# The last attention block and the first feed-forward block in another order

## The chip, the cores and the metric

One core of a Trainium2 chip runs the kernel. The metric is the device time of one execution in microseconds; the time of a kernel is the median of its runs.

## The reference

`x` is 2 x 4096 tokens of 512 float32 features. Six modulation vectors per batch come from a small vector `L0_c`. Then, cut to what matters:

```python
mod = (_silu(L0_c) @ L0_wmod).reshape(L0_c.shape[0], 6, 1, -1)
sa, ca, ga, sb, cb, gb = (mod[:, 0], mod[:, 1], mod[:, 2], mod[:, 3], mod[:, 4], mod[:, 5])
...
h = _layernorm(x) * (1 + ca) + sa
x = x + ga * attention(h)      # below
h = _layernorm(x) * (1 + cb) + sb
x = x + gb * (relu(h @ W1 + b1) @ W2 + b2)
```

`attention` mixes each token with the one before it, six times with different weights, and projects each mix with a 512 x 512 matrix (w, k, a, v, r, g). From w, k, a, v it makes a linear recurrence over time, multiplies by sigmoid(r), normalizes in 16 groups, multiplies by sigmoid(g) and projects with W_out. The feed-forward has 2048 hidden features. The two gates `ga`, `gb` are kept at least 0.25 in size.

## The kernel before, in words

**Blocks.** The tokens are 16 blocks of 512. All attention blocks run first, then all feed-forward blocks. Every float32 matrix product is three TensorE matmuls on parts (`split_product`, L67 to L69): high by high, high by low, low by high. ScalarE makes a high part by a rounding copy (`weight_hi` L146, `hi_piece` L681), VectorE a low part by a subtraction (`weight_lo` L152, `lo_piece` L1064).

**An attention block on TensorE** is six projections of 48 matmuls, in the order w, k, a, v, r, g, with the output projection of the block before (`output`, 48 matmuls) between r and g. A projection takes four pieces (24 pieces in all; pieces 16 to 19 are r's, 20 to 23 g's). Piece n is mixed from ScalarE's scaled copy (`scale_prev`) and h (`mix_piece`, VectorE L1059), then split. `piece(i, n)` on VectorE is `mix_piece(n + 1)` and `lo_piece(n)`. `use_a`, `use_v`, `scan`, `use_r` on VectorE form the recurrence; `use_v` also frees the PSUM banks of projection v (`v_out`). `turn` transposes the result into `turned`; `group_sum`, `group_center`, `group_variance`, `group_scale`, `turn_back`, `gate_y`, `y_lo_chunk` are the group normalization and the gating. On ScalarE, `copy_output(j, s)` empties the two PSUM banks of the output projection: its quarters 2 and 3 wait for copies 0 and 1.

**The next block's rows.** `layer_norm_stats` on VectorE (L1034) leads to moments (six or nine tiny steps) and a power on GpSimd (`layer_norm_rstd`, L1472), to a normalization on ScalarE (`layer_norm`, L759), to four 32 x 32 transposes on VectorE (`turn_rows`, L1051), to sixteen 64 KB DMAs on SyncE that exchange the squares (`exchange_rows`, L431), and to the modulation on ScalarE (`modulated`, L751). In the last attention block the rows are those of feed-forward block 0: `x`, biased, plus the gated attention output of block 0 (`bias_first`, `join_first`). `split_h` then makes their high and low parts (L1316, L1318).

**A feed-forward block on TensorE** is 16 chunks j: `up(j)` (12 matmuls) and `down(j - 2)` (12 matmuls), at the end down(14) and down(15). Between them `relu` on ScalarE (L1747), `hidden_hi` on VectorE (L1824) and `hidden_lo` on GpSimd (L1899) form the hidden chunk's parts, named hid_hi(j) and hid_lo(j) here. The first feed-forward block also finishes the last attention block: each engine has a function `alongside(j)` that is called once in each chunk. It holds the group normalization, the splits of the remaining quarters of W1 and W2 (`part_lo(count, slot, ready)`, where count is the number of ScalarE's weight parts that must be done), the last output projection (on TensorE ahead of up(0,9)) and the gate of the feed-forward (`feed_forward_gate`). The same block prepares block 1: `join` in three steps of four operations, `layer_norm_stats` with its moments, `layer_norm`, `turn_blocks`, then SyncE's `turn` (L1647), `modulated` (L1740) and `split_h` (L1815, L1817).

**Order.** Each engine runs its instructions in the written order and waits on semaphores. SyncE issues all DMAs, in the written order too.

```python
    JOIN_AT, LN_AT, T_AT = 5, 8, 12
    DELAY = 3
```

These give the chunks in which a block prepares the next one. In block 0 everything is DELAY chunks later.

Of the kernel before, what the change touches and what calls it, by code (L numbers as in the profile page):

```python
# [188 lines left out]
def attention(nc, ctx, x, o_out, gate_dram, mixes, w_proj, w_out, b_out, gn, cT_in, c_rows, wmod,  # L189
# [214 lines left out]
    def sync(sp):  # L404
# [115 lines left out]
        exchange_rows(blocks, first_n)  # L520
        phase_done(4)
        load_w2(0)
        for s in range(SUB):
            store_o(blocks - 2, s)
# [139 lines left out]
    def scalar(act):  # L664
# [234 lines left out]
        def last_body(i):  # L899
# [23 lines left out]
            pieces(i, 20, 23)  # L923
            for s in range(SUB):
                layer_norm(i + 1, s)
            pieces(i, 23, 24)
            out_of_psum(i, 4, (0, 1))
            copy_output(j, 0)
            out_of_psum(i, 4, (2, 3))
            weight_hi(act, w1_in[1], w_raw[:, 1], w_hi[:, 1], f_hi_set)  # L930
            copy_output(j, 1)
            modulated(blocks, range(KC))
            copy_output(j, 2)
            copy_output(j, 3)
            weight_hi(act, w2_in[0], w_raw[:, KC], w_hi[:, KC], f_hi_set)
# [39 lines left out]
    def vector(dve):  # L975
# [60 lines left out]
        def first_moments():  # L1036
            dve.wait_ge(ln_stats, SUB)
            moments_steps(dve, ln_step, 0, stats, less_mean[:], var_eps[:], scratch, -0.5)

# [301 lines left out]
        def last_body(i):  # L1341
# [27 lines left out]
            piece(i, 17)  # L1369
            for q in range(SUB):  # L1370
                if q == 2:
                    use_a(i, 2)
                    use_v(i, 0)
                    piece(i, 18)
                    use_a(i, 3)
                    use_v(i, 1)
                    piece(i, 19)
                dve.wait_ge(first_step, 2 * q + 2)
                layer_norm_stats(blocks, q)
            use_v(i, 2)  # L1380
            use_v(i, 3)
            for c in range(KC - 1):
                piece(i, 20 + c)
                y_lo_chunk(j, c)
            y_lo_chunk(j, KC - 1)
            piece(i, 23)
            scan(i, 0)
            for q in range(SUB):
                turn_rows(blocks, q)
            for c in range(1, KC):  # L1390
# [8 lines left out]
            for c in range(KC):  # L1399
                group_sum(i, c)  # L1400
# [4 lines left out]
        def alongside(j):  # L1405

            if j == 0:
                group_center(last, 0)
                group_center(last, 1)
                part_lo(3, KC, w2_ready[0])  # L1410
            elif j == 1:
                group_center(last, 2)
# [3 lines left out]
            elif j == 2:  # L1416
                group_variance(last, 2)
                group_variance(last, 3)
                part_lo(2, 1, w1_ready[1])
# [17 lines left out]
            elif j == 8:  # L1437
                part_lo(6, 3, w1_ready[3])
            elif j == 9:
                part_lo(7, W2_SLOT[2], w2_ready[2])  # L1440
            elif j == 11:
                feed_forward_gate()
# [5 lines left out]
    def gpsimd(pool):  # L1448
# [21 lines left out]
        def layer_norm_rstd(b):  # L1470
            pool.wait_ge(ln_step, MOMENT_STEPS + b)
# [15 lines left out]
        def next_norm(b):  # L1487
            moments(b)
            layer_norm_rstd(b)
# [518 lines left out]
```

## Time and profile before

| what | value |
|---|---|
| median of 3 runs | 2671.43 us (2670.51 to 2672.27) |
| profiled execution, its own time | 2670.9 us |
| its span, first to last instruction | 2668.6 us |
| TensorE busy | 2635.5 us, 99% |
| VectorE busy | 1795.5 us, 67% |
| ScalarE busy | 1119.1 us, 42% |
| GpSimd busy | 744.7 us, 28% |
| TensorE's mean granted clock | 0.999 of full speed |

A busy time is the sum of an engine's instructions, without the waits between them. Times in the profile count from the first instruction. The last attention block and the first feed-forward block meet at about 1250 us.

### The profile page before, as it was taken

How to read it: one execution, taken by the hardware profiler on the slowest of the kernel's cores; microseconds unless marked ns; L12 is line 12 of the kernel's file. 1: busy time of each engine (PE TensorE's matmuls, PEld its weight loads, DVE VectorE, ACT ScalarE, POOL GpSimd, SP SyncE). 2: the span in 40 equal slices, each digit the busy share in tenths (PEclk: the TensorE clock that was granted, in tenths of full speed). 3: DMA queues.
4: the chain of work that ended last, by engine and by line, in shares of the span. 5: the costliest groups of instructions: out<-in, count | busy, mean ns of one | idle time of the engine just before them, and what ended most of it. 6: DMA issues, size and time to landing. Idle time of an engine off the chain costs nothing.

```text
span 2668.6 us, 35461 instructions
## 1 busy us (share of the span) xinstructions
PE 2635.5 (99%) x11544; PEld 2161.2 (81%) x11544; DVE 1795.5 (67%) x2853; ACT 1119.1 (42%) x1823; POOL 744.7 (28%) x685
## 2 busy tenths in 40 slices
PE   8899999999999999998999999999999999999999
PEld 5688888888888888886878888888888888888887
DVE  7999999988999999987654445454544354445442
ACT  7667777777677776765311111111111111111111
POOL 1332112333321123322522232222222222222222
PEclk9999999999999999999999999999999999999999
DMA  5122211111121112134121221112120212022110
GB/s 197 26 49 50 51 36 43 43 45 42 47 51 51 36 43 48 44 94 126 64 75 23 56 63 47 47 31 63 47 63 16 63 50 60 16 63 59 51 32 16
DMA packets 321571, 141.87 MB, mean 53 GB/s; under 512 B 268801, under 2 KB 268929, under 8 KB 321537
## 3 DMA queue, kind: packets, MB, share of 16 engines
q1 hardware_dynamic: 321536, 141.46, 20.2%
q8 instruction: 17, 0.28, 0.1%
q14 instruction: 18, 0.14, 0.0%
HBM read 75.34 MB, written 33.57 MB: 41 GB/s over the span
## 4 chain that ended last, share of the span: by engine, by line
PE 92%; DVE 4%; ACT 1%; issue 1%; DMA 1%; SPq 0%; POOL 0%; DVEq 0%; POOLq 0%; ACTq 0%
PE ps L67 30%; PE ps L69 30%; PE ps L68 30%; DVE mixed_in L1059 1%; PE ps L601 1%; DVE w_lo L1064 1%; DMA part_tile<-in_wmod_t 0%; SPq L1647 0%; PE ps L567 0%; DVE w_lo L152 0%; DMA o<-o_stage 0%; ACT w_hi L146 0%; DVE x2t L1098 0%; DVE turned L1135 0%; DVE w_lo L1079 0%
## 5 line engine op out<-in xcount | busy, mean ns | idle before, releaser
L1899 POOL TENSOR_TENSOR hid_lo<-hid,hid_hi 128x512 fp32r<-128x512 f32 x256 | 379.8, 1484 | 991.2 <-DVE hid_hi L1824 991.2
L1747 ACT ACTIVATE hid<-ps,b 128x512 f32<-128x512 f32 x256 | 176.2, 688 | 1032.9 <-PE ps L69 1032.9
L67 PE MATMUL ps<-w_hi 128*128 128x512 f32 x1520 | 593.7, 391 | 10.5 <-DVE x2t L1090 4.3
L68 PE MATMUL ps<-w_lo,w_hi 128*128 128x512 f32 x1520 | 592.3, 390 | 0.0
L69 PE MATMUL ps<-w_hi,w_lo 128*128 128x512 f32 x1520 | 592.2, 390 | 0.0
L1824 DVE CAST hid_hi<-hid 128x512 fp32r<-128x512 f32 x256 | 109.5, 428 | 708.3 <-PE ps L69 614.8
L67 PE MATMUL ps<-h_hi,w_hi 128*128 128x512 f32 x1024 | 399.3, 390 | 6.7 <-DVE h_lo L1318 2.8
L67 PE MATMUL ps<-w_hi,hid_hi 128*128 128x512 f32 x1024 | 398.7, 389 | 2.6 <-DVE w_lo L152 2.0
L68 PE MATMUL ps<-h_lo,w_hi 128*128 128x512 f32 x1024 | 398.4, 389 | 0.0
L69 PE MATMUL ps<-h_hi,w_lo 128*128 128x512 f32 x1024 | 398.4, 389 | 0.0
L68 PE MATMUL ps<-w_lo,hid_hi 128*128 128x512 f32 x1024 | 398.4, 389 | 0.0
L69 PE MATMUL ps<-w_hi,hid_lo 128*128 128x512 f32 x1024 | 398.3, 389 | 0.0
L681 ACT ACTIVATE w_hi<-mixed_in 128x512 fp32r<-128x512 f32 x380 | 240.1, 632 | 276.1 <-PE ps L69 257.2
L67 PEld LDWEIGHTS ps<-w_hi 128*128 128x128 f32 x1520 | 285.5, 188 | 76.0 <-DVE x2t L1090 5.8
L69 PEld LDWEIGHTS ps<-w_hi,w_lo 128*128 128x128 f32 x1520 | 285.7, 188 | 59.6
L68 PEld LDWEIGHTS ps<-w_lo,w_hi 128*128 128x128 f32 x1520 | 285.7, 188 | 58.6 <-issue 0.2
L1064 DVE TENSOR_TENSOR w_lo<-mixed_in,w_hi 128x512 fp32r<-128x512 f32 x380 | 262.4, 691 | 77.2 <-ACT w_hi L681 76.6
L1059 DVE SCALAR_TENSOR_TENSOR mixed_in<-hT,unmix,mixed_in 128x512 f32<-128x512 f32 x380 | 280.2, 737 | 0.1
L673 ACT ACTIVATE mixed_in<-hT,mix 128x512 f32<-128x512 f32 x380 | 271.7, 715 | 2.3 <-DVE w_lo L1064 2.3
L1495 POOL TENSOR_TENSOR g_var<-g_sum,share 128x16 f32<-128x16 f32 x64 | 33.0, 516 | 802.5 <-DVE g_sum L1140 802.5
L67 PEld LDWEIGHTS ps<-h_hi,w_hi 128*128 128x128 f32 x1024 | 192.1, 188 | 50.0 <-DVE h_lo L1817 4.6
L67 PEld LDWEIGHTS ps<-w_hi,hid_hi 128*128 128x128 f32 x1024 | 192.3, 188 | 43.8 <-DVE w_lo L152 2.9
(135 smaller groups left out, 3406.0 us busy)
## 6 DMA issues: line engine op xcount, KB each, us to landing
x2t<-in_x SPq DMA_DIRECT2D x31, 1024.0 KB, 5.4
o<-o_stage SPq DMA_DIRECT2D x64, 256.0 KB, 2.0
x2t<-turned SPq DMA_DIRECT2D x240, 64.0 KB, 2.3
xn<-o SPq DMA_DIRECT2D x15, 1024.0 KB, 6.2
xn<-hT SPq DMA_DIRECT2D x240, 64.0 KB, 2.3
out<-x2t SPq DMA_DIRECT2D x15, 1024.0 KB, 8.0
w_raw<-in_W SPq DMA_DIRECT2D x8, 1024.0 KB, 6.0
part_tile<-in_wmod_t SPq DMA_DIRECT2D x16, 256.0 KB, 2.6
```

The lines of the kernel that those rows point to most:

```text
L67: pe.matmul(acc, a_hi, b_hi, start=first, stop=False)
L68: pe.matmul(acc, a_hi, b_lo, start=False, stop=False)
L69: return pe.matmul(acc, a_lo, b_hi, start=False, stop=last)
L601: last = pe.matmul(proj_bank(o), w_raw[:, 0, k, o * P:(o + 1) * P], piece_tile(0, k), start=k == 0, stop=k == KC - 1)
L673: act.activation(piece_tile(b, n), hT[:, c, 0:TOK], ACT.Copy, scale=mix[:, n:n + 1]).then_inc(prev_scaled, 1)
L681: act.activation(in_hi[:, n % HI_RING], mixed_in[:, n % F32_RING], ACT.Copy)\
L1059: dve.scalar_tensor_tensor(made, hT[:, c, 1:1 + TOK], unmix[:, n:n + 1], made, ALU.mult, ALU.add).then_inc(mix_ready, 1)
L1064: dve.tensor_tensor(in_lo[:, n % HI_RING], mixed_in[:, n % F32_RING], in_hi[:, n % HI_RING].bitcast(F32), ALU.subtract)\
L1495: pool.tensor_tensor(g_var[:, c, :], g_sum[:, c, :], share[:], ALU.mult)\
L1747: act.activation(hid[:, j % 2], up_bank[j % 2], ACT.Relu, bias=b1[:, j:j + 1])\
L1824: dve.tensor_copy(hid_hi[:, j % 2], hid[:, j % 2]).then_inc(hid_hi_set, 1)
L1899: pool.tensor_tensor(hid_lo[:, j % 2], hid[:, j % 2], hid_hi[:, j % 2].bitcast(F32), ALU.subtract).then_inc(hid_lo_set, 1)
```

## The change

It touches the last attention block and the first feed-forward block alone.

- VectorE, last attention block: use_v of chunks 0 and 1 stand ahead of piece 18; the four statistics stand together, with six new small steps (`last_moments`, the function `moments_steps` of the first block) behind them in place of GpSimd's nine; all of y_lo and the four `turn_rows` stand ahead of piece 20; each piece from 20 on is followed by its scan; the low half of W2's first quarter moves here from chunk 0, and the four group sums to chunk 0.
- ScalarE: `layer_norm` stands ahead of piece 21 instead of behind piece 22; copies 0 and 1 of the output stand between the pieces; copies 2 and 3 come behind the split of W2's first quarter.
- SyncE: the load of W2's first quarter is ahead of the row exchange.
- GpSimd: only power, product and `set_current` are left for this block.
- First feed-forward block: the low half of W1's second quarter moves from chunk 2 to chunk 1, the gate from 11 to 8; the join for block 1 (three steps, in chunks 8, 9, 10 before) is in chunk 8, its statistics in 8 (11 before), normalization in 9 (12), turning in 10 (13).

```diff
@@ -517,9 +517,9 @@
         load_w1(2)
         phase_done(3)
         load_w1(3)
-        exchange_rows(blocks, first_n)
         phase_done(4)
         load_w2(0)
+        exchange_rows(blocks, first_n)
         for s in range(SUB):
             store_o(blocks - 2, s)
         sp.wait_ge(blocks_turned, KC * blocks)
@@ -920,19 +920,20 @@
                 pieces(i, n, n + 1)
             act.wait_ge(first_step, 2 * SUB)
             weight_hi(act, w1_in[0], w_raw[:, 0], w_hi[:, 0], f_hi_set)
-            pieces(i, 20, 23)
+            pieces(i, 20, 21)
             for s in range(SUB):
                 layer_norm(i + 1, s)
-            pieces(i, 23, 24)
             out_of_psum(i, 4, (0, 1))
             copy_output(j, 0)
+            pieces(i, 21, 22)
             out_of_psum(i, 4, (2, 3))
+            copy_output(j, 1)
+            pieces(i, 22, 24)
             weight_hi(act, w1_in[1], w_raw[:, 1], w_hi[:, 1], f_hi_set)
-            copy_output(j, 1)
             modulated(blocks, range(KC))
+            weight_hi(act, w2_in[0], w_raw[:, KC], w_hi[:, KC], f_hi_set)
             copy_output(j, 2)
             copy_output(j, 3)
-            weight_hi(act, w2_in[0], w_raw[:, KC], w_hi[:, KC], f_hi_set)
             out_of_psum(i, 5, range(KC))
 
         last = blocks - 1
@@ -1036,6 +1037,12 @@
         def first_moments():
             dve.wait_ge(ln_stats, SUB)
             moments_steps(dve, ln_step, 0, stats, less_mean[:], var_eps[:], scratch, -0.5)
+
+        def last_moments():
+            dve.wait_ge(ln_rstd, 2 * blocks)
+            dve.wait_ge(ln_stats, SUB * (blocks + 1))
+            moments_steps(dve, ln_step, MOMENT_STEPS + blocks - 1, stats, less_mean[:], var_eps[:],
+                          scratch, -0.5)
 
         def layer_norm(b):
 
@@ -1367,27 +1374,24 @@
             join_first(SUB - 1)
             use_a(i, 1)
             piece(i, 17)
+            use_v(i, 0)
+            use_v(i, 1)
+            piece(i, 18)
             for q in range(SUB):
-                if q == 2:
-                    use_a(i, 2)
-                    use_v(i, 0)
-                    piece(i, 18)
-                    use_a(i, 3)
-                    use_v(i, 1)
-                    piece(i, 19)
                 dve.wait_ge(first_step, 2 * q + 2)
                 layer_norm_stats(blocks, q)
+            last_moments()
+            piece(i, 19)
+            use_a(i, 2)
+            use_a(i, 3)
             use_v(i, 2)
             use_v(i, 3)
-            for c in range(KC - 1):
-                piece(i, 20 + c)
+            for c in range(KC):
                 y_lo_chunk(j, c)
-            y_lo_chunk(j, KC - 1)
-            piece(i, 23)
-            scan(i, 0)
             for q in range(SUB):
                 turn_rows(blocks, q)
-            for c in range(1, KC):
+            for c in range(KC):
+                piece(i, 20 + c)
                 scan(i, c)
             for c in range(KC):
                 use_r(i, c)
@@ -1396,8 +1400,7 @@
                 turn(i, c, EXCHANGE * blocks)
             for c in range(KC):
                 split_h(c)
-            for c in range(KC):
-                group_sum(i, c)
+            part_lo(3, KC, w2_ready[0])
 
         last = blocks - 1
         last_body(last)
@@ -1405,10 +1408,12 @@
         def alongside(j):
 
             if j == 0:
+                for c in range(KC):
+                    group_sum(last, c)
                 group_center(last, 0)
                 group_center(last, 1)
-                part_lo(3, KC, w2_ready[0])
             elif j == 1:
+                part_lo(2, 1, w1_ready[1])
                 group_center(last, 2)
                 group_variance(last, 0)
                 group_center(last, 3)
@@ -1416,7 +1421,6 @@
             elif j == 2:
                 group_variance(last, 2)
                 group_variance(last, 3)
-                part_lo(2, 1, w1_ready[1])
             if 3 <= j < 3 + KC:
                 group_scale(last, j - 3)
                 turn_back(last, j - 3)
@@ -1436,10 +1440,9 @@
                     y_lo_chunk(last, c)
             elif j == 8:
                 part_lo(6, 3, w1_ready[3])
+                feed_forward_gate()
             elif j == 9:
                 part_lo(7, W2_SLOT[2], w2_ready[2])
-            elif j == 11:
-                feed_forward_gate()
             elif j == 12:
                 part_lo(8, W2_SLOT[3], w2_ready[3])
 
@@ -1467,8 +1470,8 @@
             pool.wait_ge(pool_step, steps + 8)
             pool.tensor_tensor(var_eps[:], m2, diff, ALU.add).then_inc(ln_step, 1)
 
-        def layer_norm_rstd(b):
-            pool.wait_ge(ln_step, MOMENT_STEPS + b)
+        def layer_norm_rstd(b, steps):
+            pool.wait_ge(ln_step, steps)
             pool.tensor_tensor(rstd[:], var_eps[:], half[:, 0:SUB], ALU.pow)\
                 .then_inc(ln_rstd, 1)
             pool.wait_ge(ln_rstd, 2 * b + 1)
@@ -1486,7 +1489,7 @@
 
         def next_norm(b):
             moments(b)
-            layer_norm_rstd(b)
+            layer_norm_rstd(b, MOMENT_STEPS + b)
             set_current(b)
 
         def group_rstd(j, c):
@@ -1515,7 +1518,7 @@
         pool.memset(ln_eps[:], LN_EPS).then_inc(const_set, 1)
         pool.memset(ones[:], 1.0).then_inc(const_set, 1)
         pool.wait_ge(const_set, 8)
-        layer_norm_rstd(0)
+        layer_norm_rstd(0, MOMENT_STEPS)
         pool.wait_ge(late_const_in, 4 * 16)
         next_norm(1)
         with pool.Fori(1, blocks - 1) as i:
@@ -1524,7 +1527,8 @@
 
         for c in range(KC):
             group_rstd(last - 1, c)
-        next_norm(blocks)
+        layer_norm_rstd(blocks, 2 * MOMENT_STEPS + blocks - 1)
+        set_current(blocks)
 
         def alongside(j):
 
@@ -1556,7 +1560,6 @@
 
 
     JOIN_AT, LN_AT, T_AT = 5, 8, 12
-    DELAY = 3
 
     def sb(name, shape, dt=F32):
         return ctx.enter_context(nc.sbuf_tensor(name, shape, dt))
@@ -1863,16 +1866,18 @@
                     fold_bias(i, j - JOIN_AT)
                 if before and j < SUB:
                     scale_sum(i - 1, j)
-                later = 0 if before else DELAY
                 if not before:
                     alongside(j)
-                if after and JOIN_AT + later <= j < JOIN_AT + later + 3:
-                    join(i + 1, j - JOIN_AT - later)
-                if after and j == LN_AT + later:
+                    if j == LN_AT:
+                        for step in range(3):
+                            join(i + 1, step)
+                elif after and JOIN_AT <= j < JOIN_AT + 3:
+                    join(i + 1, j - JOIN_AT)
+                if after and j == LN_AT:
                     layer_norm_stats(i + 1)
-                if after and j == LN_AT + later + 1:
+                if after and j == LN_AT + 1:
                     layer_norm(i + 1)
-                if after and j == LN_AT + later + 2:
+                if after and j == LN_AT + 2:
                     turn_blocks(i + 1)
             if after:
                 split_h(i + 1)
@@ -1905,7 +1910,7 @@
                 first = isinstance(i, int) and i == 0
                 if first:
                     alongside(j)
-                if after and j == LN_AT + (DELAY if first else 0):
+                if after and j == LN_AT:
                     layer_norm_rstd(i + 1)
 
         body(0, True)
```

`moments_steps` is in both kernels:

```python
    dve.tensor_tensor(diff, mean_e, mean_o, ALU.subtract).then_inc(step, 1)
    dve.scalar_tensor_tensor(m2, m2_e, D * LN_EPS, m2_o, ALU.add, ALU.add).then_inc(step, 1)
    dve.tensor_tensor(mean, mean_e, mean_o, ALU.add).then_inc(step, 1)
    dve.wait_ge(step, steps_before + 3)
    dve.scalar_tensor_tensor(diff, diff, 0.25, diff, ALU.mult, ALU.mult).then_inc(step, 1)
    dve.tensor_scalar(mean, mean, halved, None, ALU.mult).then_inc(step, 1)
    dve.wait_ge(step, steps_before + 5)
    dve.scalar_tensor_tensor(var_eps, m2, 1.0 / D, diff, ALU.mult, ALU.add).then_inc(step, 1)
```

## Rows read from the trace of the kernel before

**Rows 1.** Timeline of TensorE: start us, us, instruction, [idle before, releaser].

```profile
1214.45 0.50 PE L67 MATMUL ps<-w_hi 128*128 128x512 f32 x1 [1.50 <-DVE x2t L1090]
...
1230.65 0.50 PE L67 MATMUL ps<-w_hi,y_hi 128*128 128x512 f32 x1 [1.61 <-ACT o_stage L781]
...
1250.63 0.47 PE L67 MATMUL ps<-h_hi,w_hi 128*128 128x512 f32 x1 [2.81 <-DVE h_lo L1318]
...
1263.17 0.50 PE L67 MATMUL ps<-w_hi,hid_hi 128*128 128x512 f32 x1 [1.95 <-DVE w_lo L152]
...
1317.93 0.50 PE L67 MATMUL ps<-w_hi,hid_hi 128*128 128x512 f32 x1
...
1356.14 0.50 PE L67 MATMUL ps<-h_hi,w_hi 128*128 128x512 f32 x1 [2.55 <-DVE h_lo L1817]
```

**Rows 2.** Windows: stretch, length, busy us (instructions) by engine, clock, DMA share, GB/s.

```profile
1210.74:1359.33 148.59, 136.55 (x586) 108.50 (x584) 98.90 (x145) 55.05 (x74) 54.85 (x42) 1.00 0.33 91
1430.00:1578.59 148.59, 148.59 (x657) 123.06 (x656) 75.02 (x121) 23.82 (x35) 42.19 (x29) 1.00 0.17 49
```

**Rows 3.** Timeline, the chain of the rows, engine by engine.

```profile
1217.00 0.20 POOL L1456 TENSOR_TENSOR scratch<-stats 128x4 f32<-128x4 f32 x1 [37.82 <-DVE stats L1034]
...
1224.38 1.01 POOL L1472 TENSOR_TENSOR rstd<-var_eps,half 128x4 f32<-128x4 f32 x1
...
1225.71 2.93 ACT L759 ACTIVATE first<-x2t,negated,rstd 128x512 f32<-128x512 f32 x4 [4.09 <-POOL negated L1475]
...
1230.99 2.46 DVE L1051 STREAM_TRANSPOSE turned<-first 128x512 f32<-128x512 f32 x4
...
1233.49 11.70 SPq L431 DMA_DIRECT2D first<-turned  x16
...
1246.94 2.93 ACT L751 ACTIVATE hT<-first,current 128x512 f32<-128x512 f32 x4 [12.89 <-DMA first<-turned]
```

**Rows 4.** Timeline of VectorE: a piece's mix, and the statistics behind the piece.

```profile
1208.20 0.75 DVE L1059 SCALAR_TENSOR_TENSOR mixed_in<-hT,unmix,mixed_in 128x512 f32<-128x512 f32 x1
...
1209.46 1.28 DVE L1034 BATCH_NORM_STATS2 stats<-x2t 128x6 f32<-128x512 f32 x2
```

**Rows 5.** Timeline of VectorE: the first of the six steps in the feed-forward.

```profile
1331.41 0.17 DVE L77 TENSOR_TENSOR f_scratch<-f_stats 128x4 f32<-128x4 f32 x1
```

**Rows 6.** Page, windows and timeline: a weight load, two exchanges, the second one's course.

```profile
w_raw<-in_W SPq DMA_DIRECT2D x8, 1024.0 KB, 6.0
...
1239.00:1243.00 4.00, 4.00 (x19) 3.30 (x19) 2.57 (x2) 0.00 (x0) 0.00 (x0) 1.00 0.64 98
1343.00:1347.00 4.00, 4.00 (x19) 3.33 (x18) 0.24 (x1) 0.69 (x1) 1.29 (x1) 1.00 0.97 157
...
1338.57 0.33 SPq L545 DMA_DIRECT2D f_gate<-f_gate_rows  x1
...
1340.38 11.87 SPq L1647 DMA_DIRECT2D xn<-hT  x16
...
1354.02 2.93 ACT L1740 ACTIVATE hT<-xn,f_current 128x512 f32<-128x512 f32 x4 [7.80 <-DMA xn<-hT]
```

**Rows 7.** Timeline of GpSimd: hid_lo(2) and hid_lo(4), with powers between.

```profile
1269.10 2.90 POOL L1899 TENSOR_TENSOR hid_lo<-hid,hid_hi 128x512 fp32r<-128x512 f32 x1
...
1281.26 1.30 POOL L1899 TENSOR_TENSOR hid_lo<-hid,hid_hi 128x512 fp32r<-128x512 f32 x1
```

**Rows 8.** Timeline of VectorE and GpSimd in chunks 8 and 9.

```profile
1299.28 2.28 DVE L152 TENSOR_TENSOR w_lo<-w_raw,w_hi 128x2048 fp32r<-128x2048 f32 x1
...
1299.44 3.27 POOL L1899 TENSOR_TENSOR hid_lo<-hid,hid_hi 128x512 fp32r<-128x512 f32 x1 [3.76 <-DVE hid_hi L1824]
...
1302.97 2.50 DVE L1790 TENSOR_TENSOR xn<-xn,o_gate 128x512 f32<-128x512 f32 x4 [1.41 <-DMA xn<-o]
...
1315.25 0.43 DVE L1824 CAST hid_hi<-hid 128x512 fp32r<-128x512 f32 x1 [9.78 <-PE ps L69]
...
1317.80 3.59 DVE L1793 TENSOR_TENSOR x2t<-x2t,o_bias 128x512 f32<-128x512 f32 x4
```

## Prediction

> **What bounds the kernel now.** I read the engine shares first, then TensorE's waits, then every queue around them. TensorE is busy nearly all the time, so only the places where it stands still can pay. The waits list names a few microseconds each, and most of them lie in the stretch that the diff touches: [rows 1] show there a wait for VectorE's use of v (1.50 us), for a copied output (1.61), for the low half of h (2.81), for the low half of the first W2 quarter (1.95), and for h of the second block (2.55). A named wait is less than its price, since matmuls restart slowly behind it, so I price the stretch as a whole: from the first matmul of projection r (1210.7) to the fourth quarter of the second block's first group (1359.3) 586 matmuls start in 148.59 us; a stretch of the same length in steady feed-forward work holds 657 [rows 2]. The difference is 71 matmuls of 148.59 / 657 = 0.226 us, **16.1 us**: all that this change can win. The granted clock is 1.00 in both rows, the upper level, so clock is no part of it. All else of the kernel is unchanged.
>
> Why TensorE waits: the input rows of the feed-forward come late. GpSimd's moments start at 1217.00, when VectorE's statistics are done, and run to 1224.3, its power to 1225.4; only then ScalarE normalizes (1225.71, after 4.09 us idle), VectorE turns (1230.99, four in 2.4 us), SyncE exchanges (1233.49), and ScalarE modulates (1246.94, after 12.89 us idle) [rows 3]. The copies of the attention output wait on ScalarE behind the normalization, the second W2/W1 halves behind the exchange.
>
> **The change, part by part.** I walk through it in the time of the old trace, which holds until 1212.8. Twelve matmuls take 2.71 us, so unhindered projection r runs 1210.7 to 1221.6, output(j) to 1232.4, g to 1243.3, and the first group up(0,0) starts there.
>
> *v first.* VectorE ends piece 17 at 1209.46; a piece takes 1.26 us (1208.20 to 1209.46), a single 512-wide operation about 0.6 [rows 4]. use_v(0), use_v(1) now stand there: done 1210.7, before TensorE wants the bank at 1212.8. That wait goes. Piece 18 ends 1211.9, needed 1216.1.
>
> *Moments on VectorE.* Four statistics end at 1214.4. The same function runs in the feed-forward at 0.17 us a step [rows 5]: six steps take 1.0 us at most; I take 0.7, as half of them follow without a wait between. On GpSimd it was 7.3. So 1215.1; GpSimd's power takes 1.0 [rows 3] and `negated` 0.2: 1216.4. Behind it on VectorE: piece 19 until 1216.4 (needed 1218.8), use_a/use_v 2 and 3 until 1218.8, four y_lo until 1221.2 (needed one after another from 1221.6). This is the tightest cover of the attention part, about 2 us; without it each microsecond costs one.
>
> *Normalization.* ScalarE has pieces 19 to 21 and the first W1 split (1.8) ahead of it and starts about 1217.2, ends 1220.0: 8.5 us earlier than before. copy_output(0) follows output's first quarter at 1224.5, copy_output(1) its second at 1227.2. TensorE wants these at 1227.0 and 1229.7, they are done 1225.1 and 1227.9. Both copy waits go.
>
> *Rows turned first.* turn_rows runs 1221.2 to 1223.6; nothing is queued on ScalarE that it waits for. Behind it come pieces 20 to 23, each with a scan of 1.2: the first low half is ready 1224.9, needed 1232.4 (7.5 us of cover), the last at 1231.6. Then scan, use_r, W1's low half: 1237.4.
>
> *The exchange.* SyncE issues W2's first quarter at 1221.7 (r is done), then the sixteen exchange DMAs from 1223.7. Before, issue to modulation took 1246.94 - 1233.49 = 13.45 us [rows 3]; so rows are in at 1237.2. New is 1 MB just ahead on the same queue, such a load landing in 6.0 us; the exchange alone keeps the DMA engines at 0.64 of their time, and at 0.97 where it shared them with the loads of the gate [rows 6]. Bounds: 0, if the free 0.36 of the engines absorbs it, and 6.0, if all queues behind it. With those loads (0.75 MB) issued from 1338.57, 1.8 us ahead of it, the second exchange took 1354.02 - 1340.38 = 13.6 us from issue to ScalarE [rows 6], so I take 0. The Trainium skill (DMA: Bandwidth & Descriptors, "Queues, rings and completion order") says that each DMA engine takes the descriptors of one ring in order; alone it points to the late side, but the sharing just told shows the backlog worked off.
>
> *Split of h.* turn ends 1239.8, four splits of 1.06 end 1240.9 to 1244.1; TensorE wants them 1243.3 to 1245.4. That wait (2.81 and three small ones behind it) goes, with 1.3 us of cover. W2's high half is on ScalarE right after modulation, the low half at 1246.3 on VectorE, needed at 1251.5: the 1.95 goes. Copies 2 and 3 and g end about 1245 on ScalarE, before up(0,0) ends, so the 0.8 for `hid` goes.
>
> *First chunks.* Group sums now stand behind hid_hi(0) and part_lo(2) in chunk 1. VectorE: hid_hi(0) 1247.4, centers 1251.0, ScalarE's two squares and then relu(1) 1252.2, needed 1254.2; part_lo(2) 1254.9, needed 1259.7. GpSimd: hid_lo(1) beside that subtraction is slow (3.27 us beside such a one [rows 8], 1.30 where it ran free [rows 7]), ends 1256.1, needed 1257.0. The first variance comes 1257.2, its three GpSimd steps take 3.9, hid_lo(2) ends 1262.5 to 1264.1 where TensorE wants 1262.4. Before, from the start of hid_lo(2), itself slow (2.90), to that of hid_lo(4) two rounds with their powers took 1281.26 - 1269.10 = 12.2 us [rows 7]; TensorE's two rounds take 10.8. From 1261.2 hid_lo(4) would so end at 1274.7 and is wanted at 1273.3; with a short first one it ends 1273.1. So 0 to 1.6 with the last powers, I take **0.5 lost**.
>
> *Chunk 8.* One VectorE block now: after hid_hi(8) part_lo(6) 2.2 and the gate's five small steps, an estimate of 2.0 with one of them held up by hid_lo (old stamps again), to 1303.5, when xn has come (1302.97); three joins of 2.4 to 1310.8; statistics and moments 3.2 to 3.4, to 1314.1. hid_hi(9) is released at 1315.25 [rows 8]: 1.1 us to spare. part_lo(7) behind it already makes TensorE wait at 1317.93 [rows 1]; this stays, **0.4** with its restart. Bound: where GpSimd interferes four joins take 3.59 [rows 8]; three times that is 3.5 more, less the 1.1: 2.4 lost. GpSimd has no work then, so 0.
>
> *Second rows.* Normalization is in chunk 9, the turn in chunk 10: ready 1325.6 instead of 1340.3 [rows 6]. SyncE's gate store stands ahead of the exchange and follows the last output's stores; the gate is now made in chunk 8, so that its round trip through memory runs during chunks 9 and 10 instead of behind chunk 11. The exchange is in at 1340 (at worst, with the round trip late, some 4 us more). ScalarE modulates after relu(15): three groups of 2.71 stand between the end of up(0,15) and TensorE's 1353.4 (1356.14 less the wait), so at 1345.9; h is split, four of 1.06 behind hid_hi(15), from 1349.7 to 1353 or, beside hid_lo, 1354: wanted 1353.4 to 1355.5. The 2.55 and its three followers go, covered by 5 us at the DMA and 1.5 at the splits.
>
> **The sum.** 16.1 - 0.5 - 0.4 = **15.2 us**. The profiled execution took 2670.9 by its own time, so 2655.7; the median shown is 2671.43, 0.5 above it: **2656.2**.
>
> **Rivals.** (a) *Rows late behind W2's quarter.* If the 1 MB delays the exchange by its full 6.0, h comes 6.0 - 1.3 = 4.7 late and the chunk chain about 1 more: 9.5 won, 2661.9. Against it speaks the second exchange. (b) *The GpSimd chain or chunk 8 eats some.* The centers, moved part_lo(2) and powers collide: 1.6, plus up to 1 at relu(2), or 2.4 in chunk 8: 12 to 14 won, about 2658.5. For it: hid_lo beside a long VectorE subtraction took 3.27 instead of 1.30 [rows 7, 8]. By the Trainium skill (SBUF — State Buffer, "SBUF: two separate sides") GpSimd and a VectorE operation with two SBUF inputs hold their shared port for a whole instruction, whichever starts first; the trace agrees with its 1.30 and 3.27. (c) *The rows come no earlier*, since something I have not seen holds the exchange: then the v and copy gains are given back at h, and only the second block's wait (2.55 and some 0.9 behind it) and W2's 1.95 go, less the 0.4: 5 us, 2666.4. Against it: each releaser in [rows 3] is moved. (d) *Slower: the last four pieces.* They now queue behind turn_rows, and so behind ScalarE's normalization. From the point where that ends more than 7.5 us behind 1221 each microsecond is lost on TensorE, and beyond 7.5 + 15.2, at about 1244, the kernel is slower: with normalization 1 us past that, 2672.4 at the profile's scale. Even the old end of 1228.6 is far from it.
>
> **Chances.** Forecast 0.62, (a) 0.12, (b) 0.18, (c) 0.05, (d) 0.03. 0.2% is 5.3 us, about what a measurement tells from nothing. All but (c) and (d) are beyond it: faster 0.93, same 0.04, slower 0.03. The range runs from the whole 16.1 won with a microsecond of spread (2654.8) over (b) to (a): 2662.0.
>
> **What would show it.** After: SyncE's exchange starts near 1224 and ScalarE's modulation near 1237; copies 0 and 1 near 1225 and 1227; no wait of TensorE over 0.5 us between 1210 and 1343 except near 1263 (hid_lo(2)) and at down(0,8); down(0,0) at 1251.5; the second exchange about 26 us after hid_hi(8). I am wrong if modulation starts after 1239, if hid_lo(2) ends after 1264, or if hid_hi(9) comes later than about 1303.7.

## The result and the profile after

The kernel after takes 2655.49 us (median of 4 runs, 2655.22 to 2655.74), the kernel before 2670.97 us in its four: 15.5 us less, a ratio of 0.994 with a 95% interval of 0.9928 to 0.9951. The forecast was 2656.2 us in a range of 2654.8 to 2662.0.

The profiled execution of the kernel after took 2655.53 us by its own time; its span is 2653.7 us, 14.9 less than before. First TensorE's waits of the whole kernel, from the waits view (us in total, times, longest):

```profile
PE ps L567 <- DMA wmod_y<-in_wmod: 6.5, 2, 5.2
PE ps L67 <- DVE w_lo L1071: 2.9, 2, 2.4
PE ps L67 <- DVE x2t L1097: 2.6, 1, 2.6
PE ps L67 <- ACT x2t L716: 2.3, 2, 1.5
PE ps L601 <- DVE square_normed L1066: 1.7, 1, 1.7
PE ps L67 <- ACT decay L716: 1.5, 1, 1.5
PE ps L67 <- POOL hid_lo L1904: 0.6, 1, 0.6
```

None of the five waits of [rows 1] is there; what is left lies outside the stretch (the one for hid_lo is at 2644.8). The windows view of the stretch (columns as in [rows 2]):

```profile
1210.74:1343.50 132.76, 132.69 (x585) 109.31 (x584) 102.79 (x152) 55.57 (x75) 48.30 (x33) 1.00 0.37 101
```

TensorE is busy for 132.69 of 132.76 us and starts 585 matmuls in it, where [rows 2] has 586 in 148.59. The chain of the rows, engine by engine, in the timeline after (it answers to [rows 3] and [rows 5]):

```profile
1215.15 0.17 DVE L77 TENSOR_TENSOR scratch<-stats 128x4 f32<-128x4 f32 x1
...
1216.03 1.45 POOL L1475 TENSOR_TENSOR rstd<-var_eps,half 128x4 f32<-128x4 f32 x1 [35.63 <-DVE var_eps L84]
...
1217.91 2.94 ACT L759 ACTIVATE first<-x2t,negated,rstd 128x512 f32<-128x512 f32 x4
...
1221.94 2.48 DVE L1058 STREAM_TRANSPOSE turned<-first 128x512 f32<-128x512 f32 x4
...
1222.47 0.37 SPq L501 DMA_DIRECT2D w_raw<-in_W  x1
1224.45 11.83 SPq L431 DMA_DIRECT2D first<-turned  x16
...
1225.19 0.60 ACT L781 ACTIVATE o_stage<-ps 128x512 f32<-128x512 f32 x1 [3.38 <-PE ps L69]
...
1227.91 0.60 ACT L781 ACTIVATE o_stage<-ps 128x512 f32<-128x512 f32 x1
...
1238.03 2.94 ACT L751 ACTIVATE hT<-first,current 128x512 f32<-128x512 f32 x4 [5.44 <-DMA first<-turned]
```

The transposes and the exchange start 9.0 us earlier than in [rows 3], the modulation 8.9. VectorE goes from y_lo straight into the transposes, and they have no idle time before them: the normalized rows were there. The exchange took 13.6 us from issue to modulation with the 1 MB load ahead of it, 13.5 before without.

I laid the two traces side by side matmul by matmul, counted from the first matmul of the output projection. Start of the same matmul after minus before:

| first matmul of | before | after | difference | won since the row above |
|---|---|---|---|---|
| projection r | 1210.72 | 1211.39 | +0.67 | |
| output | 1223.45 | 1222.28 | -1.17 | 1.84 (use_v) |
| projection g | 1236.78 | 1233.15 | -3.63 | 2.46 (copies) |
| up(0,1) | 1254.53 | 1246.76 | -7.77 | 4.14 (h of block 0 with restarts) |
| up(0,2) | 1258.19 | 1249.47 | -8.72 | 0.95 (hid) |
| up(0,3) | 1266.03 | 1254.91 | -11.12 | 2.40 (W2's low half) |
| up(0,5) | 1276.91 | 1266.02 | -10.89 | -0.23 (hid_lo(2)) |
| down(0,15) | 1350.71 | 1339.82 | -10.89 | 0 |
| up(1,1) | 1360.14 | 1345.26 | -14.88 | 3.99 (h of block 1) |

The 0.67 in the first row arose in the first microseconds of the execution. Since then 15.55 us were won.

Chunks 8 and 9 on VectorE, in the timeline after ([rows 8] before):

```profile
1288.04 0.43 DVE L1827 CAST hid_hi<-hid 128x512 fp32r<-128x512 f32 x1 [1.43 <-PE ps L69]
1288.38 2.28 DVE L152 TENSOR_TENSOR w_lo<-w_raw,w_hi 128x2048 fp32r<-128x2048 f32 x1
1290.59 1.26 DVE L177 COPY gate_cols<-later 128x8 f32<-128x8 f32 x1
...
1292.57 2.49 DVE L1793 TENSOR_TENSOR xn<-xn,o_gate 128x512 f32<-128x512 f32 x4
1294.98 2.49 DVE L1796 TENSOR_TENSOR x2t<-x2t,o_bias 128x512 f32<-128x512 f32 x4
1297.58 2.50 DVE L1799 TENSOR_TENSOR x2t<-x2t,xn 128x512 f32<-128x512 f32 x4
...
1304.36 0.43 DVE L1827 CAST hid_hi<-hid 128x512 fp32r<-128x512 f32 x1 [0.89 <-PE ps L69]
```

The three joins run one behind the other at 2.4 to 2.6 us each and hid_hi(9) still waits for TensorE, not TensorE for it: 0.89 us are left of the 1.1 forecast.

### The profile page after: what moved, and what is told of

The parts are those of the page before. It is cut to its first block, busy times and chain, and to the rows that moved or that the text cites. A ratio compares the mean times of both kernels' runs of the same rounds, so it can differ in the third digit from the quotient of the medians.

```text
span 2653.7 us, 35458 instructions
## 1 busy us (share of the span) xinstructions
PE 2631.0 (99%) x11544; PEld 2162.2 (81%) x11544; DVE 1800.1 (68%) x2859; ACT 1119.0 (42%) x1823; POOL 738.8 (28%) x676
## 4 chain that ended last, share of the span: by engine, by line
PE 95%; DVE 3%; issue 1%; ACT 1%; DMA 0%; SPq 0%; DVEq 0%; POOLq 0%; POOL 0%; ACTq 0%
PE ps L67 32%; PE ps L69 32%; PE ps L68 31%; DVE mixed_in L1066 1%; PE ps L601 1%; DVE w_lo L1071 0%; DMA wmod_y<-in_wmod 0%; DVE x2t L1105 0%; DVE w_lo L1086 0%; PE ps L567 0%; ACT w_hi L681 0%; DVE square_normed L1157 0%; DVE xn L1856 0%; DVE gates L1119 0%; DVE g_sum L1147 0%
## 5 line engine op out<-in xcount | busy, mean ns | idle before, releaser
L68 PEld LDWEIGHTS ps<-w_lo,hid_hi 128*128 128x128 f32 x1024 | 192.4, 188 | 40.0
```

What stands on the lines that cost most here:

```text
L68: pe.matmul(acc, a_hi, b_lo, start=False, stop=False)
```

## The experiments

Each was run against the kernel before, in three groups on three chips. Copies behind the pieces, v late and the last pair of runs were in one group with the unchanged kernel after, and are compared with it there. In the other two groups the kernel after did not run; a loss against it is then the median less 2655.5 us from another group. The kernel before took 2670.94 and 2670.70 us in those two, against the 2670.97 beside that 2655.5. "In the trace" means the same matmul-by-matmul count as above, in one profiled execution, from projection r on.

### v first, alone

```diff
             piece(i, 17)
+            use_v(i, 0)
+            use_v(i, 1)
             for q in range(SUB):
                 if q == 2:
                     use_a(i, 2)
-                    use_v(i, 0)
                     piece(i, 18)
                     use_a(i, 3)
-                    use_v(i, 1)
                     piece(i, 19)
```

> The kernel before with one edit: use_v(0) and use_v(1) ahead of piece 18. Theory (a stall ahead of a later, unmoved release is swallowed there): TensorE no longer waits at 1214.45 (1.84 us with its restart), but the first copy of the output is still behind the normalization on ScalarE, so the wait there grows from 1.6 to about 3.4 us and nothing is won: 0 to 0.3 us against before. Rival (every removed stall counts by itself): 1.8 us faster than before.

2671.76 us (2669.47 to 2672.60) against 2670.94, ratio 1.0001 (0.9992 to 1.0011): nothing won. TensorE's waits in its stretch (same columns as above):

```profile
PE ps L67 <- ACT o_stage L781: 2.8, 2, 2.6
PE ps L67 <- DVE h_lo L1318: 2.8, 1, 2.8
PE ps L67 <- DVE w_lo L152: 2.0, 1, 2.0
PE ps L67 <- DVE h_lo L1817: 1.6, 1, 1.6
PE ps L67 <- ACT hid L1747: 0.6, 1, 0.6
PE ps L67 <- DVE y_lo L1161: 0.6, 1, 0.6
```

The wait for v is gone, which wins 1.82 us from projection r on. It came back within 16 us of the trace: 0.8 with a new wait of 0.6 for y_lo, the rest as a first copy wait of 2.6 instead of 1.61. At output's third quarter this trace is where that of before is (1230.78 and 1230.65). The second block's wait is 1.6 instead of 2.55 for another reason: its exchange was issued in 10.9 us here and in 11.9 before.

This trace shows one thing more. Behind the 1.95 us wait for W2's low half seven matmuls in a row start 0.43 us after the one before, instead of 0.227:

```profile
1263.10:1266.70 3.60, 3.60 (x9) 2.85 (x10) 3.14 (x5) 1.65 (x3) 3.11 (x4) 0.55 0.36 136
```

The eighth column is the granted clock, 0.55 in this window, so nearly all of it at the lower level of 1.2 GHz, after TensorE had stood still three times for 0.6 to 2.8 us in the 16 us ahead. Over that group of twelve matmuls it costs 1.6 us against the trace of before, which has about the same three waits and a clock of 1.00. The Trainium skill (TensorE: Matmul & The Clock Gate, "What's actually happening") has a throttled clock as the default, which activity releases; the trace agrees in its two levels and in the return while TensorE was busy.

### Moments back on GpSimd

```diff
-            last_moments()
             piece(i, 19)
...
-        layer_norm_rstd(blocks, 2 * MOMENT_STEPS + blocks - 1)
-        set_current(blocks)
+        next_norm(blocks)
```

> The kernel after with the moments of the last block's rows back on GpSimd. Theory (rows' chain with covers): normalization starts 6 us later (about 1223.8 instead of 1217.9), turned rows 3 us later, exchange 3 us later, and of these 3 about 0.6 are lost at the copies, 1.1 at the split of h, 1 at hid_lo(2): 2.7 us lost (1.5 to 4.5) against the kernel after. Rival (the moments were the main thing and all is on the path): 6 us lost. Rival (the order of VectorE alone does it): nothing lost.

2655.38 us (2655.02 to 2656.66): nothing lost. My theory fell here. Timeline of GpSimd, ScalarE and VectorE:

```profile
1215.61 0.73 DVE L1066 SCALAR_TENSOR_TENSOR mixed_in<-hT,unmix,mixed_in 128x512 f32<-128x512 f32 x1
1215.83 2.38 POOL L1458 TENSOR_TENSOR scratch<-stats 128x4 f32<-128x4 f32 x1 [34.80 <-DVE stats L1035]
...
1218.07 1.27 DVE L1097 TENSOR_TENSOR x2t<-x2t,ps 128x512 f32<-128x512 f32 x2
1218.16 0.20 POOL L1459 TENSOR_TENSOR scratch<-stats 128x4 f32<-128x4 f32 x1
...
1219.49 0.52 POOL L1470 TENSOR_TENSOR var_eps<-scratch 128x4 f32<-128x4 f32 x1
1220.09 1.33 POOL L1474 TENSOR_TENSOR rstd<-var_eps,half 128x4 f32<-128x4 f32 x1
...
1221.85 2.93 ACT L759 ACTIVATE first<-x2t,negated,rstd 128x512 f32<-128x512 f32 x4 [4.15 <-POOL negated L1477]
...
1222.70 2.83 DVE L1058 STREAM_TRANSPOSE turned<-first 128x512 f32<-128x512 f32 x4 [0.94 <-ACT first L759]
```

The nine moments took 4.2 us here, not the 7.3 of [rows 3]: only the first was held up, beside VectorE's piece; the seven behind it took 0.20 us each beside use_v, whose second input is a PSUM tile. And the normalization, 3.9 later than in the kernel after by the stamps (3.3 without the 0.67 by which this trace started later), made VectorE wait 0.94 us, since y_lo stands ahead of the transposes anyway. The last transpose ends 1.1 us later by the stamps, 0.4 without the start, and the cover ahead of h took that up: no matmul between projection r and the second block's first group starts later than in the kernel after, counted from projection r.

### Transposes behind the last pieces

```diff
-            for q in range(SUB):
-                turn_rows(blocks, q)
             for c in range(KC):
                 piece(i, 20 + c)
+            scan(i, 0)
+            for q in range(SUB):
+                turn_rows(blocks, q)
+            for c in range(1, KC):
                 scan(i, c)
```

> The kernel after with the four row transposes behind the last four pieces and the first scan again. Theory: the pieces follow copies 0 and 1 on ScalarE, so the transposes end about 10 us later (1234.6 instead of 1224.4), rows are in at about 1248; h then costs TensorE 7.7 us and its restarts 0.9: 8.7 us lost against the kernel after (7.5 to 10). Rival (the moments alone bring the rows early enough): under 3 us lost.

2663.43 us (2662.09 to 2664.32): 7.9 lost, as the theory had it within its range. TensorE's first matmul on h, and the windows on both sides of it:

```profile
1249.51 0.77 PE L67 MATMUL ps<-h_hi,w_hi 128*128 128x512 f32 x1 [5.91 <-DVE h_lo L1325]
```

```profile
1249.50:1253.50 4.00, 4.00 (x10) 3.19 (x11) 3.90 (x7) 3.95 (x7) 0.00 (x0) 0.54 0.42 132
1254.00:1258.00 4.00, 4.00 (x19) 3.30 (x19) 3.77 (x7) 2.50 (x2) 1.30 (x1) 1.00 0.98 327
```

The wait is 5.9, not 7.7 (the exchange took 12.5 us from issue to modulation, 1245.82 - 1233.36, a microsecond less than in the kernel after). The clock after it added what was missing: ten matmuls in 4.0 us at 0.54, nineteen in the next 4.0 at 1.00. In the trace 7.91 are lost, 6.07 by the first matmul on h and 1.8 in the twelve behind it.

### Block 1 prepared late, and block 1 alone prepared early

In the kernel after, back to the old chunks:

```diff
-                feed_forward_gate()
             elif j == 9:
                 part_lo(7, W2_SLOT[2], w2_ready[2])
+            elif j == 11:
+                feed_forward_gate()
...
-                    if j == LN_AT:
-                        for step in range(3):
-                            join(i + 1, step)
+                    if JOIN_AT + 3 <= j < JOIN_AT + 6:
+                        join(i + 1, j - JOIN_AT - 3)
...
-                if after and j == LN_AT:
+                later = 0 if before else 3
+                if after and j == LN_AT + later:
                     layer_norm_stats(i + 1)
```

and so for `layer_norm`, `turn_blocks` and GpSimd's power.

> The kernel after with the preparation of block 1 in its old chunks (join in 8, 9, 10, statistics 11, gate 11, normalization 12, turn 13). Theory (the second block's h wait stands alone): the 2.71 and the three restarts of 1.28 come back, 4.0 us lost against the kernel after, and the wait at down(0,8) stays as it is. Rival (the earlier first block gives the old order enough time too): 0 lost.

2659.05 us (2657.92 to 2659.30): 3.6 lost, 3.0 in the trace. The exchange there (timeline of SyncE and ScalarE) went in 12.7 us instead of the 13.6 of [rows 6]:

```profile
1330.22 10.88 SPq L1651 DMA_DIRECT2D xn<-hT  x16
...
1342.91 2.94 ACT L1744 ACTIVATE hT<-xn,f_current 128x512 f32<-128x512 f32 x4 [6.84 <-DMA xn<-hT]
```

That is the 0.9 missing, in the trace, from the 4.0 expected: sixteen issues took 10.9 us here and 11.9 in [rows 6]. The kernel before with this edit alone (the reverse of the diff above, applied to it):

> The kernel before with only the preparation of block 1 moved (join in chunk 8, its statistics in 8, normalization in 9, turn in 10, gate in 8). Theory (it adds to the rest): 4.0 us faster than before, all of it at the second block's first group. Rival (the chunk 8 block on VectorE delays the low half of W2's third quarter): 2 us or less won.

2668.20 us (2666.91 to 2668.86) against 2670.70, ratio 0.9988 (0.9978 to 0.9997): 2.5 won, less than the 4.0. The trace has the 4.0 at its place (1.96 behind before at down(0,15), 2.04 ahead at up(1,1)), and down(0,8) waits no longer than before. What is missing was lost earlier, at matmuls that the edit does not touch: the clock fell twice behind TensorE's waits for h and for W2's low half.

```profile
1263.40:1267.30 3.90, 3.84 (x11) 3.04 (x12) 3.23 (x6) 1.86 (x4) 3.32 (x4) 0.61 0.41 152
1250.90:1254.40 3.50, 3.50 (x9) 2.81 (x10) 3.40 (x7) 1.49 (x3) 0.00 (x0) 0.56 0.50 190
```

The later fall (the first line) alone sets this trace back by 1.6 us against that of before, which had neither. So the gain at its place adds, as expected. For the medians it is not shown that the clock took the missing 1.5 us.

### The exchange ahead of the load

```diff
+        exchange_rows(blocks, first_n)
         phase_done(4)
         load_w2(0)
-        exchange_rows(blocks, first_n)
```

> The kernel after with the load of W2's first quarter behind the row exchange again. Theory (the load ahead costs the exchange nothing): issue to modulation stays at 13.5 us (13.58 after, 13.45 before), and as W2's quarter now lands about 2 us behind modulation, the first relu is up to 1 us late and hid_lo(2) adds to TensorE's wait: 0.3 to 1.2 us lost against the kernel after. Rival (the 1 MB ahead delayed the exchange): the exchange gets shorter by 1 us or more and the time stays or falls.

2657.01 us (2656.73 to 2657.25): 1.5 lost. In the timeline of SyncE, ScalarE and TensorE the exchange is no faster without the load ahead of it (1239.17 - 1225.64 = 13.5 us), and ScalarE now waits for W2:

```profile
1225.64 11.78 SPq L431 DMA_DIRECT2D first<-turned  x16
...
1239.17 2.94 ACT L751 ACTIVATE hT<-first,current 128x512 f32<-128x512 f32 x4 [5.38 <-DMA first<-turned]
1243.94 1.92 ACT L146 ACTIVATE w_hi<-w_raw 128x2048 fp32r<-128x2048 f32 x1 [1.83 <-DMA w_raw<-in_W]
...
1264.87 0.50 PE L67 MATMUL ps<-w_hi,hid_hi 128*128 128x512 f32 x1 [0.39 <-POOL hid_lo L1904]
```

Those 1.83 us reach TensorE through relu(0) and hid_lo(2) as 0.39 us, 0.5 in the trace. The other microsecond is not explained by the stretch: this trace started projection r at 1212.59, 1.2 us later than the kernel after, and why it started later stays open. So the order of load and exchange is worth 0.5 us in the stretch.

### Chunk 8 longer

```diff
                     if j == LN_AT:
                         for step in range(3):
                             join(i + 1, step)
+                        dve.wait_ge(joined, SUB)
+                        for n in range(6):
+                            dve.bn_stats(idle_stats[:, n, :], xt[:, 1, n % SUB, :])\
+                               .then_inc(idle_done, 1)
```

> The kernel after with six idle statistics operations of 0.6 us (they write a tile that nobody reads) in VectorE's block of chunk 8. Theory (0.9 us of cover ahead of hid_hi(9), then one for one through the low half of W2's third quarter): hid_hi(9) 2.7 us late, TensorE's wait at down(0,8) grows from 0.2 to about 2.9, 2.7 us lost against the kernel after. Rival (hid_hi is two groups ahead of its use, so the block is hidden): nothing lost.

2659.47 us (2659.19 to 2659.57): 4.0 lost, 4.2 in the trace. TensorE's timeline and windows around down(0,8):

```profile
1309.12 0.50 PE L67 MATMUL ps<-w_hi,hid_hi 128*128 128x512 f32 x1 [2.66 <-DVE w_lo L152]
```

```profile
1309.10:1313.50 4.40, 4.38 (x13) 3.46 (x14) 2.76 (x4) 0.00 (x0) 1.11 (x1) 0.63 0.00 0
```

The wait is the one expected: six operations took 3.6 us, 0.9 of them were covered, and 2.6 were lost at down(0,8). The rest, 1.6 us, is the clock again, 0.63 in the window behind the wait. So the cover in chunk 8 is 0.9 us, and past it the price was more than one for one here because the clock fell.

### Copies behind the pieces

```diff
             out_of_psum(i, 4, (0, 1))
             copy_output(j, 0)
-            pieces(i, 21, 22)
             out_of_psum(i, 4, (2, 3))
             copy_output(j, 1)
-            pieces(i, 22, 24)
```

with `pieces(i, 21, 24)` ahead of them.

> The kernel after with copies 0 and 1 of the output behind pieces 21 to 23 on ScalarE again. Theory (a copy behind work that comes later costs what it is late): copy 0 ends at about 1232.1 where TensorE wants it at 1227.7, 4.4 us lost against the kernel after, less the 0.2 at hid_lo(2); and if the granted clock falls behind so long a wait, as it did in three runs so far, 1.5 to 1.9 more: 4.2 or about 6. Rival (the wait is taken up by the slack ahead of h): under 1 us lost.

2663.13 us (2661.89 to 2663.78), 7.4 more than the kernel after in the same group, 6.9 in the trace. TensorE's timeline and windows:

```profile
1232.86 0.79 PE L67 MATMUL ps<-w_hi,y_hi 128*128 128x512 f32 x1 [4.24 <-ACT o_stage L781]
```

```profile
1232.90:1238.00 5.10, 5.10 (x12) 4.03 (x13) 5.10 (x7) 3.63 (x6) 0.00 (x0) 0.50 0.70 146
1238.10:1243.00 4.90, 4.90 (x23) 4.04 (x22) 4.83 (x9) 4.90 (x7) 0.00 (x0) 1.00 0.10 36
```

The wait of 4.24 is the theory's 4.4; the clock cost 2.5 instead of the 1.5 to 1.9 I allowed: twelve matmuls at 0.50, the half clock, before it rose. Nothing downstream took any of it up.

### v late in the kernel after

```diff
-            use_v(i, 0)
-            use_v(i, 1)
-            piece(i, 18)
             for q in range(SUB):
+                if q == 2:
+                    use_a(i, 2)
+                    use_v(i, 0)
+                    piece(i, 18)
+                    use_a(i, 3)
+                    use_v(i, 1)
                 dve.wait_ge(first_step, 2 * q + 2)
                 layer_norm_stats(blocks, q)
             last_moments()
             piece(i, 19)
-            use_a(i, 2)
-            use_a(i, 3)
             use_v(i, 2)
```

> The kernel after with use_v(0) and use_v(1) back in their old places between the statistics. Theory (the same edit is worth nothing alone and its full price in company): TensorE waits again for use_v(1), 1.84 us with the restart, and nothing behind takes it up but the 0.2 at hid_lo(2): 1.6 to 1.9 us lost against the kernel after. Rival (it is worth nothing here too): 0.

2657.32 us (2657.23 to 2658.28), 1.6 more than the kernel after in the same group, 1.8 in the trace, all of it at the one wait:

```profile
1215.15 0.50 PE L67 MATMUL ps<-w_hi 128*128 128x512 f32 x1 [1.51 <-DVE x2t L1097]
```

This edit moves piece 18 and two use_a as well, but the wait that came back is the one for use_v. Removing that wait is worth nothing in the kernel before and 1.6 us in the kernel after.

### The last two waits

```diff
             elif j == 1:
-                part_lo(2, 1, w1_ready[1])
                 group_center(last, 2)
-                group_variance(last, 0)
                 group_center(last, 3)
+                group_variance(last, 0)
+                part_lo(2, 1, w1_ready[1])
                 group_variance(last, 1)
...
             elif j == 8:
                 part_lo(6, 3, w1_ready[3])
+                part_lo(7, W2_SLOT[2], w2_ready[2])
                 feed_forward_gate()
-            elif j == 9:
-                part_lo(7, W2_SLOT[2], w2_ready[2])
```

> The kernel after with two low halves moved: W2's third quarter from chunk 9 to chunk 8 ahead of the gate, and in chunk 1 the one of W1's second quarter behind the first variance (order: center 2, center 3, variance 0, low half, variance 1). Theory (the last two waits of the stretch): the 0.34 at down(0,8) and the 0.23 at hid_lo(2) go, 0.5 to 0.6 us faster than the kernel after. Rival (hid_hi(9) then comes 1.3 us late and costs TensorE that, or relu(2) delays up(0,4)): same or slower.

2654.86 us (2654.74 to 2656.17). It was run again in one group with the kernel after:

> The kernel after with the two low halves moved (W2's third quarter into chunk 8 ahead of the gate; W1's second quarter behind the first variance), beside the unchanged kernel after. Theory: 0.4 to 0.6 us faster than the unchanged one, no wait of TensorE over 0.1 us left in the stretch. Rival: no difference.

> The kernel after, unchanged, beside the other kernels of this group. Theory: 15 to 16 us faster than before; no stretch between projection r and the second feed-forward block with a granted clock under 1.00. Rival: it too has executions with a fallen clock and so a spread of some us, as the kernel before has.

2655.61 us (2654.87 to 2656.12) and 2655.72 us (2655.19 to 2655.95): no difference that these runs can tell. Both traces have 0.36 us won, all at down(0,8), which no longer waits. The 0.23 at hid_lo(2) stayed. GpSimd's timeline, first in the kernel after, then in the first of the two runs, shows why:

```profile
1257.95 0.60 POOL L1498 TENSOR_TENSOR g_var<-g_sum,share 128x16 f32<-128x16 f32 x1 [1.23 <-DVE g_sum L1147]
```

```profile
1257.36 2.20 POOL L1497 TENSOR_TENSOR g_var<-g_sum,share 128x16 f32<-128x16 f32 x1 [1.22 <-DVE g_sum L1147]
```

The variance came earlier (this trace runs 1.0 us behind that of the kernel after), but its first step on GpSimd, 0.60 us in the kernel after, took 2.20 beside the long subtraction that now stood behind it. This agrees with the exclusive port of the Trainium skill (SBUF — State Buffer, "SBUF: two separate sides"): what was won in order was lost at the port. In this group the kernel before took 2672.82 us, so the kernel after was 17.1 faster there (ratio 0.9936, 0.9923 to 0.9950); its own five runs lie within 0.8 us of one another, the ten of before within 2.0, and those of before in all groups within 4.5.

## Why the prediction was right, and where it was not

**The ceiling** of 16.1 us was the right frame: 15.55 were won in the trace, and the two losses that remain, 0.36 at down(0,8) and 0.23 at hid_lo(2), make up the difference.

**The terms.** v, copies, split of h, hid, W2's low half and the second rows all went, as the table shows, and the chain's stamps came within 0.3 us of those forecast once the 0.67 of the start is added (transposes 1221.2, exchange 1223.7, modulation 1237.2). The 0.5 for hid_lo(2), chosen within 0 to 1.6 and not worked out, was 0.23. In chunk 8 the gate with its held-up step took what was forecast; the slack of 1.1 was 0.89, since the joins up to the statistics took 7.6 us (1292.57 to 1300.19) instead of 7.3. One sign of being wrong was named too tightly for a trace that starts late: hid_hi(9) came at 1304.36, 1303.7 less the start, and cost nothing.

**The step that failed** is the one on the moments. I read "the input rows come late" off a chain in which GpSimd's moments took 7.3 us, and set 0.7 against this 7.3 as if the place had no part in it. Put back on GpSimd they cost TensorE nothing: they took 4.2 us there, and VectorE's y_lo covered most of it. The normalization came forward by 8.5 us; with the moments on GpSimd it still came forward by 5.2 (1225.71 to 1221.85, with 1.34 of later start), through the earlier statistics and the shorter moments that went with them. The place of the transposes is needed (7.9 lost without it). Whether it would do without the earlier statistics, or without ScalarE's normalization ahead of piece 21, no run shows. The prediction's total did not depend on this, as it counted TensorE's waits and not the chain.

**Rival (a)** is refused: 13.6 us with the load ahead, 13.5 without, and with the order put back the exchange got no shorter. Over all traces the exchange took 12.5 to 14.7 us from issue to modulation with the load 2 us ahead (chunk 8 longer and v late, at 14.3 and 14.7, stand above the rest) and 13.0 to 13.5 without, so a delay of a microsecond now and then is not excluded, one of six is. **Rival (b)** came true for 0.23 us only. Of **(c)** the general idea was tested by the edit of v alone: a wait removed ahead of one that does not move is given back in full. **(d)** did not happen; the pieces kept their cover.

**"Clock is no part of it"** was right for the profiled execution of before and too narrow for the kernel. Five of the experiments' traces (v alone, second rows alone, transposes behind, chunk 8 longer, copies behind) show a granted clock of 0.50 to 0.63 behind waits of 2 to 6 us, the first two behind waits that the kernel before has too. For the timed runs the record has the mean granted clock of each. Of 43 runs of the kernel before, 16 have 0.997 and a median of 2672.6 us (2671.42 to 2673.77), 27 have 0.998 to 1.000 and a median of 2670.7 (2669.28 to 2672.73); the 1.9 between them is the size of one fall. None of nine runs of the kernel after is below 0.998. In the group where the gain was 17.1, nine of the ten runs of before have 0.997. This supports the reading that falls of the clock spread the runs of before over 4.5 us and raised the gain from 15.5 to 17.1, and is no proof of it: where in those runs the clock fell is not on record, and the groups ran on different chips.

## What to carry to other kernels

Count what the bounding engine fails to start in a whole stretch against the same length of undisturbed work; this gives the ceiling, and then look for each wait's releaser. A single edit can be worth nothing until the last wait of its chain has moved, and its full price afterwards, so edits that feed one another are judged in company, by taking one away from the finished order. An operation that looks long on an idle engine is worth moving only if the wait that it ends reaches the bounding engine: with the moments on GpSimd ScalarE waited 4.15 us for them and TensorE not at all.

## What the runs showed of the hardware that I had not expected

- A wait of TensorE of 2 us and more can cost more than itself: behind waits of 1.95 to 5.9 us six to ten matmuls in a row started 0.43 us after the one before instead of 0.227, at a granted clock of 0.50 to 0.63 in the windows shown. Where the trace compared had the same wait or none, this added 1.6 to 2.5 us. After the same 1.95 us wait the profiled execution of the kernel before had no fall, so it is not certain to come.
- GpSimd's nine tiny moments took 7.3 us in one place and 4.2 in another; single ones took 0.20 to 0.52 us or 1.9 to 2.4. The 0.20 stood beside VectorE's use_v, which reads one of its inputs from PSUM, the long ones beside pieces, with both inputs in SBUF.
- Sixteen exchange DMAs of 64 KB were issued in 10.7 to 13.6 us, 13.3 in the second block of the kernel after. A 1 MB load 2 us ahead of them changed nothing that exceeds this spread.
